# K and V products packed into earlier weight steps, staged in four slots, with the rope sums on GpSimd and a reordered end of the FFN

## What was changed

K and V units 10 to 15 run in steps 12 to 15 instead of 12 to 17, two of them in steps 12 and 14. From unit 9 on, rotated K and V are staged in four slots each of the raw weight buffer, which is free by then. GpSimd adds all rope sums. The barrier behind the first block no longer waits for the stores from the slots; the FFN's transfer queue does. The FFN's first input statistics come a step earlier. At the end of the FFN, four subtractions go from GpSimd to VectorE, the last sequence's transposition gets a bank of its own and comes ahead of query unit 3, and query unit 4 is computed ahead of the barrier, in a bank shared by all three blocks.

```diff
+        shared = bank(root, "shared", [P, 512], F32)
...
-                U_DVE = 11
-                T_IN = NT
+                T_IN = NT - 1
+                U_RAW = 9
+                KV_AT = {11: (9,), 12: (10, 11), 13: (12,), 14: (13, 14), 15: (15,), 16: (), 17: ()}
+
+                def kv_units(t):
+                    return KV_AT.get(t, (t - KV0,) if t >= KV0 else ())
+
+                def k_store(u):
+                    return k_rot[:, :] if u < U_RAW else raw1[:, u % 4 * HALF:(u % 4 + 1) * HALF]
+
+                def v_store(u):
+                    return v_out[:, :] if u < U_RAW else raw1[:, C * 512 + u % 4 * 512:C * 512 + (u % 4 + 1) * 512]
+
+                def k_free(eng, u):
+                    if u < U_RAW:
+                        need(eng, s_kst, 16 * u)
+                    else:
+                        need(eng, s_kslot[u % 4], 16 * ((u - U_RAW) // 4))
...
                 # transfers, first block
-                    sp.wait_ge(s_kst, 16 * UNITS)
-                    sp.wait_ge(s_vst, 16 * UNITS)
+                    sp.wait_ge(s_kst, 16 * U_RAW)
+                    sp.wait_ge(s_vst, 16 * U_RAW)
...
                 # GpSimd, first block
+                        for u in kv_units(t):
                             pool.wait_ge(s_kswap, u + 1)
                             need(pool, s_krot, u)
                             pool.tensor_tensor(by_seq(k_t2[:, :]), by_seq(k_swap[:, :]), over_seqs(sin_t), ALU.mult).then_inc(s_kt2, 1)
                             pool.wait_ge(s_kt2, u + 1)
                             pool.wait_ge(s_kt1, u + 1)
-                            if u < U_DVE:
-                                need(pool, s_kst, 16 * u)
-                                pool.tensor_tensor(k_rot[:, :], k_t1[:, :], k_t2[:, :], ALU.add).then_inc(s_krot, 1)
+                            k_free(pool, u)
+                            pool.tensor_tensor(k_store(u), k_t1[:, :], k_t2[:, :], ALU.add).then_inc(s_krot, 1)
...
                 # VectorE, first block
-                            if u >= U_DVE:
-                                dve.wait_ge(s_kt1, u + 1)
-                                dve.wait_ge(s_kt2, u + 1)
-                                dve.wait_ge(s_kst, 16 * u)
-                                dve.tensor_tensor(k_rot[:, :], k_t1[:, :], k_t2[:, :], ALU.add).then_inc(s_krot, 1)
...
                 # TensorE, first block: K and V of the step's first unit, then the tile's transposes, then
+                        for u in todo[1:]:
+                            k_unit(u)
+                            v_unit(u)
...
                 # transfers, FFN
+                    for u in range(UNITS - 4, UNITS):
+                        sp.wait_ge(s_kslot[u % 4], 16 * ((u - U_RAW) // 4 + 1))
+                        sp.wait_ge(s_vslot[u % 4], 16 * ((u - U_RAW) // 4 + 1))
...
                 # VectorE, end of the FFN (wo_first_lo was GpSimd's)
                     rotate(dve, 0, 0, 0)
+                    wo_first_lo(0)
+                    wo_first_lo(1)
                     cos_part(dve, 1, b_u[1])
                     rotate(dve, 1, 0, 1)
                     residual(B - 1)
+                    wo_first_lo(2)
+                    wo_first_lo(3)
...
                 # ScalarE, end of the FFN
                     output_norm(B - 1)
+                    output_lo(B - 2)
+                    output_hi(B - 1)
                     swap(act, 2, b_u[2])
-                    output_lo(B - 2)
+                    output_lo(B - 1)
                     swap(act, 3, b_u[3])
-                    output_hi(B - 1)
-                    output_lo(B - 1)
...
                 # TensorE, end of the FFN (the last sequence is transposed into the bank bd)
                     output_rest(B - 2)
-                    queries_first(3)
                     transpose_output(B - 1)
                     output_rest(B - 1)
+                    queries_first(3)
+                    pe.wait_ge(s_n2lo, B)
+                    queries(pe, 4, b_u[2], 1, 0, 1)
...
                 # TensorE, attention
-                queries(pe, *UNIT_4)
                 run_steps(pe, step)
```

More of the change, by code:

```diff
@@ L317, in build @@
                 w_rs = alloc(st, "w_rs", [P, 3, NB], F32)
-                bk = bank(st, "a_bk", [P, 512], F32)
+                bk = shared
                 bv = bank(st, "a_bv", [P, 512], F32)
@@ L346, in build @@
                 s_kst, s_vst = sem("s_kst"), sem("s_vst")
+                s_kslot, s_vslot = ([sem(f"{n}{i}") for i in range(4)] for n in ("s_kslot", "s_vslot"))
                 s_xT, s_xhi, s_xrem, s_xlo = (sem(n) for n in ("s_xT", "s_xhi", "s_xrem", "s_xlo"))
@@ L360, in build, with v_free @@
                 W0 = 1
-                U_DVE = 11
-                T_IN = NT
+                T_IN = NT - 1
[12 more added lines that the diff above has]
+                        need(eng, s_kslot[u % 4], 16 * ((u - U_RAW) // 4))
+                def v_free(eng, u):
+                    if u < U_RAW:
+                        need(eng, s_vst, 16 * u)
+                    else:
+                        need(eng, s_vslot[u % 4], 16 * ((u - U_RAW) // 4))
                 K_SPLIT_AT = (2, 4, 6, 8)
@@ L431, in _ @@
                             load_kv(1)
-                        u = t - KV0
-                        if 0 <= u < UNITS:
+                        for u in kv_units(t):
                             sp.wait_ge(s_krot, u + 1)
                             g, half = 4 * (u // 8) + (u % 8) // 2, u % 2
-                            sp.dma_start(kt_dram[g, :, half * HALF:(half + 1) * HALF], k_rot[:, :]).then_inc(s_kst, 16)
+                            sp.dma_start(kt_dram[g, :, half * HALF:(half + 1) * HALF], k_store(u))\
+                              .then_inc(s_kst if u < U_RAW else s_kslot[u % 4], 16)
                             sp.wait_ge(s_vev, u + 1)
-                            sp.dma_start(v_dram[u % 8, :, (u // 8) * 512:(u // 8 + 1) * 512], v_out[:, :]).then_inc(s_vst, 16)
-                    sp.wait_ge(s_kst, 16 * UNITS)
-                    sp.wait_ge(s_vst, 16 * UNITS)
+                            sp.dma_start(v_dram[u % 8, :, (u // 8) * 512:(u // 8 + 1) * 512], v_store(u))\
+                              .then_inc(s_vst if u < U_RAW else s_vslot[u % 4], 16)
+                    sp.wait_ge(s_kst, 16 * U_RAW)
+                    sp.wait_ge(s_vst, 16 * U_RAW)
                 @blk.gpsimd
@@ L576, in _ @@
                             magnitudes(t - W0 + 1)
[L577 to L581, removed]
+                        if t - KV0 in K_SPLIT_AT:
+                            k_head(K_SPLIT_AT.index(t - KV0))
+                        for u in kv_units(t):
                             act.wait_ge(s_kmm, u + 1)
@@ L589, in _ @@
                             act.wait_ge(s_vmm, u + 1)
-                            need(act, s_vst, 16 * u)
-                            act.activation(v_out[:, :], b_v(u)[:, :], ACT.Copy).then_inc(s_vev, 1)
+                            v_free(act, u)
+                            act.activation(v_store(u), b_v(u)[:, :], ACT.Copy).then_inc(s_vev, 1)
                             if u == 7:
                                 split_v(1)
-                        if t == T_IN + 1:
-                            input_norm(act, 1)
+                        if t in (T_IN, T_IN + 1):
+                            input_norm(act, t - T_IN)
                 @blk.vector
@@ L684, in _ @@
                     for t in range(STEPS):
-                        b2, b3, u, w = t - 2, t - 3, t - KV0, t - W0
+                        b2, b3, w = t - 2, t - 3, t - W0
                         if t == T_IN:
@@ L741, in _ @@
                             dve.tensor_tensor(by_seq(k_t1[:, :]), by_seq(b_k[u % 2][:, :]), over_seqs(cos_t), ALU.mult).then_inc(s_kt1, 1)
-                            if u >= U_DVE:
-                                dve.wait_ge(s_kt1, u + 1)
-                                dve.wait_ge(s_kt2, u + 1)
-                                dve.wait_ge(s_kst, 16 * u)
-                                dve.tensor_tensor(k_rot[:, :], k_t1[:, :], k_t2[:, :], ALU.add).then_inc(s_krot, 1)
                             if u == 7:
                                 split_v_lo(1)
-                        if u in K_SPLIT_AT:
-                            k_head_lo(K_SPLIT_AT.index(u))
+                        if t - KV0 in K_SPLIT_AT:
+                            k_head_lo(K_SPLIT_AT.index(t - KV0))
                         if t == 3:
@@ L758, in _, with k_unit, v_unit @@
                 def _(pe):
+                    def k_unit(u):
+                        u8, c8 = u % 8, u // 8
+                        pe.wait_ge(s_klo, C if c8 == 0 else C + u8 // 2 + 1)
+                        pe.wait_ge(s_ctlo, B)
+                        need(pe, s_kt1, u - 1)
+                        cols = slice((u8 // 2) * P, (u8 // 2 + 1) * P)
+                        toks = slice((u8 % 2) * HALF, (u8 % 2 + 1) * HALF)
+                        for c in range(C):
```

(40 more changed lines are left out.)

## The computation

```python
x = x + tanh(g_xattn[0]) * L0_xattn(ctx, ctx, layernorm(x))       # one head, softmax over the context
x = x + tanh(g_ffn[0])   * L0_ffn(layernorm(x), w_gate, w_up, w_down)
x = x + tanh(g_xattn[1]) * L1_xattn(layernorm(x), ctx, ctx, mask, wq, wk, wv, wo)
x = x + tanh(g_ffn[1])   * L1_ffn(layernorm(x), ...)               # base product and low-rank experts

def L0_ffn(x, w_gate, w_up, w_down):     # inputs rounded in blocks of 32: x to fp6, weights to fp4
    inter = silu(mx(x, 3) @ mx(w_gate, 1).T) * (mx(x, 3) @ mx(w_up, 1).T)
    return mx(inter, 3) @ mx(w_down, 1).T

def L1_xattn(query, key, value, mask, wq, wk, wv, wo):             # 32 query heads, 8 key heads, 128 wide
    q, k, v = rope(heads(query @ wq)), rope(heads(key @ wk)), heads(value @ wv)
    w = softmax(where(mask, q @ k.T / sqrt(128), -1e9))
    return (w @ v) @ wo
```

## Where the time went without the edit

| What | Value |
|---|---|
| Median of 3 runs | 848.76 us (847.76 to 848.91) |
| Profiled execution | 849.85 us, span 848.0 us |
| Busy: TensorE, VectorE, ScalarE, GpSimd | 760.3, 643.3, 460.8, 331.2 us |
| Stretch 134 to 158 us: TensorE, VectorE, GpSimd busy | 15.59, 23.01, 12.70 us |
| Stretch 158 to 178 us: TensorE, VectorE, GpSimd busy | 13.19, 11.49, 6.87 us |
| Stretch 320 to 780 us: TensorE, VectorE busy | 455.89, 347.30 us of 460 |
| Rope sum of K on GpSimd, 11 times | median 1600 ns (1261 to 1625) |
| Rope sum of K on VectorE, 5 times | median 693 ns (692 to 3041) |

### Profiler output for the unedited kernel

The page is one execution under the profiler, slowest core; times in us unless marked ns, Lnnn a source line. Parts: engine busy times, 40 slices in busy tenths (PEclk is TensorE's granted clock), DMA queues, the critical chain, the costliest instruction groups (busy, mean ns, idle before and its releaser), DMA issues.

```text
span 848.0 us, 12563 instructions
## 1 busy us (share of the span) xinstructions
PE 760.3 (90%) x3896; PEld 601.3 (71%) x3904; DVE 643.3 (76%) x1210; ACT 460.8 (54%) x1161; POOL 331.2 (39%) x298
## 2 busy tenths in 40 slices
PE   3799996765777978999999999999999999998998
PEld 2677774542434557888888888888888888887875
DVE  5999999837887646777777777777778778767755
ACT  4456644433444746666666656657666666554420
POOL 2456576416666733333323332233322332333320
PEclk9699999879988989999999999999999999999999
DMA  8634332152000022113103103103103102200002
GB/s 294 224 124 150 115 116 96 62 167 82 1 2 0 1 76 74 52 26 87 50 14 88 49 12 96 41 13 112 37 0 111 37 6 58 51 0 1 1 1 100
DMA packets 52245, 55.70 MB, mean 66 GB/s; under 512 B 7576, under 2 KB 33304, under 8 KB 52192
## 3 DMA queue, kind: packets, MB, share of 16 engines
q1 hardware_dynamic: 52192, 55.09, 20.7%
HBM read 44.59 MB, written 10.49 MB: 65 GB/s over the span
## 4 chain that ended last, share of the span: by engine, by line
PE 58%; DVE 2%; issue 1%; ACT 1%; POOL 1%; POOLq 0%; ACTq 0%
PE c_o L183 7%; PE c_o L184 7%; PE c_o L185 7%; PE c_q L183 7%; PE c_q L185 7%; PE c_q L184 7%; PE c_s L1590 6%; PE c_pt L1597 3%; PE c_ot L183 2%; PE c_ot L184 2%; PE c_ot L185 2%; PE c_o L1718 0%; DVE stats L213 0%; PE c_q L1671 0%; DVE x_res L1453 0%
## 5 line engine op out<-in xcount | busy, mean ns | idle before, releaser
L1303 POOL TENSOR_TENSOR pn<-pr,rinv 128x512 f32<-128x512 f32 x64 | 66.6, 1041 | 325.7 <-DVE rinv L1434 325.7
L1343 ACT ACTIVATE pr<-sc_m,nmax 128x128 f32<-128x128 f32 x256 | 99.7, 391 | 84.5 <-DVE nmax L1429 84.5
L183 PE MATMUL c_q<-xT_hi,split 128*128 128x512 f32 x240 | 101.0, 421 | 1.8 <-PEq L829 1.8
L185 PE MATMUL c_q<-xT_hi,split 128*128 128x512 f32 x240 | 95.4, 398 | 0.0
L184 PE MATMUL c_q<-xT_lo,split 128*128 128x512 f32 x240 | 94.5, 394 | 0.0
L155 DVE TENSOR_TENSOR r_cos<-c_q,tab 128x512 f32<-128x512 f32 x60 | 41.5, 691 | 61.8 <-ACT r_swap L145 61.8
L150 POOL TENSOR_TENSOR r_sin<-r_swap,tab 128x512 f32<-128x512 f32 x64 | 82.7, 1292 | 8.9 <-ACT r_swap L145 8.2
L1361 ACT ACTIVATE oT_hi<-c_ot 128x512 fp32r<-128x512 f32 x64 | 38.3, 598 | 82.2 <-PE c_ot L185 82.0
L1590 PEld LDWEIGHTS c_s<-raw 128*128 128x128 f32 x512 | 66.6, 191 | 5.3
L1089 PE MATMUL b_gu<-wguT,x_qT 128*128 128x512 bf16 (+1 forms) x185 | 46.8, 410 | 25.8 <-DVE inter L921 16.7
L1590 PE MATMUL c_s<-raw 128*128 128x128 f32 x512 | 67.4, 274 | 0.0
(11 more groups left out here) (285 smaller groups left out, 2100.5 us busy)
## 6 DMA issues: line engine op xcount, KB each, us to landing
raw<-in_L_xattn_wq_dram SPq DMA_DIRECT2D x32, 256.0 KB, 4.0
wo_raw<-in_L_xattn_wo_dram SPq DMA_DIRECT2D x28, 256.0 KB, 2.7
kt_scratch<-k_rot SPq DMA_DIRECT2D x16, 256.0 KB, 2.1
v_scratch<-v_out SPq DMA_DIRECT2D x16, 256.0 KB, 2.7
raw<-kt_scratch SPq DMA_DIRECT2D x8, 512.0 KB, 3.7
raw<-v_scratch SPq DMA_DIRECT2D x8, 512.0 KB, 5.1
raw<-in_L_ffn_w_down_dram SPq DMA_DIRECT2D x8, 344.0 KB, 3.9
raw<-in_L_ffn_w_gate_dram SPq DMA_DIRECT2D x10, 256.0 KB, 4.2
```

What stands on the lines that cost most here:

```text
L183: pe.matmul(out_ap, lhs[0], rhs[0], start=start, stop=False)
L185: return pe.matmul(out_ap, lhs[1], rhs[0], start=False, stop=stop)
L1303: pool.tensor_tensor(pn[:, :, :], pr[:, :, :], rinv[:, :].unsqueeze(2).broadcast_to([P, R, S]), ALU.mult).then_inc(s_nrm, 1)
L1343: last = act.activation(pr[:, h, :], sc_m[:, h, :], ACT.Exp, bias=nmax[:, 1, h:h + 1], scale=L1_SCALE, accum_out=rsum[:, h:h + 1])
```

## Timing with the edit

The edit saved 1.1% of the run time.

The changed kernel takes 840.17 us (median of 4 runs, 838.41 to 840.65) against 848.84 us before (median of 4, 847.76 to 849.77): 8.7 us less, ratio 0.9893, 95% interval 0.9879 to 0.9908. The profiled executions have spans of 838.2 and 848.0 us, 9.8 us apart.

What follows compares the result with a forecast made beforehand. Attention keeps TensorE busy for nearly all its span, so earlier release should come through whole: 7.5 us (first block) plus 4.5 (end of FFN) make 12, 848.8 - 12 = 836.8, rounded to 837; range 832 to 843, faster 0.93.

Steps and rivals of the forecast that it cites:

- First block, 7.5 us forecast: End of the first block: K and V products and store waits leave the path before the FFN; net about 7.5 us.
- the 9.2 us between the last weight copy and the FFN: End of the first block: up to 9.2 us free, from last weight tile (172.0) to TensorE's FFN start (181.2).
- 2.5 to 3 us for each double step: First block: VectorE's second cosine product waits for GpSimd's sum of the first unit, costing 2.5 to 3 us per double step.
- 4.5 us back: First block: VectorE regains about 4.5 us from dropped rope sums and earlier input statistics.
- End of the FFN, 4.5 us forecast: FFN end: query product ahead of barrier, last batch in its own bank; scores start at about 309, not 313.5: 4.5 us.
- for the clock it took off 0.2 us: Whole kernel: 836.8 rounded to 837, since TensorE's clock may lose part of the gain after longer idle stretches.
- The rival: Double steps: GpSimd paces them, weight tiles slip 5 us each, moved query product delays third rotation; about 851 us; slower 0.04.
- That the moved query product would eat the gain at the end of the FFN: Rival's second half, FFN end: the moved query product delays the third rotation, so that gain is eaten too; slower 0.04.

## Review

### Why the prediction was right, and its terms too large

**The main cause.** The kernel became 8.7 us faster because the first block ends about 6 us sooner and the query product that stood between the FFN's barrier and the scores now runs ahead of that barrier. Measured from VectorE's scaling of the last gate and up tile, up to which VectorE's work is the same in both kernels, the FFN starts after 49.74 us instead of 55.81. Before, the last weight copy was done at 171.98 us and the FFN started at 181.23, because the last K and V products, the copy of V and the landing of its store came behind that tile. Now it starts 0.31 us after the last weight copy. With the first block's part alone the kernel took 841.4 us against 849.0, with the part at the end of the FFN alone 845.9, and each part alone gave its own stretch the length that it has in the changed kernel (49.74 and 27.0 us).

**What of the first block's change carries it.** No single part does. All figures here are from that scaling to the FFN's first instruction. With one K and V unit a step and the barrier behind the stores, the sums on GpSimd with earlier input statistics and slots leave 53.92 us. Freeing the barrier from there makes it 50.78. Packing instead makes it 49.70, and packing with the barrier free 49.74. So packing and the freed barrier remove the same wait, and beside the other each is worth little: 1.0 us for packing, nothing for the barrier. Even that 1.0 us did not show in the whole time: one unit a step with the barrier free took 838.1 us, 2.1 less than the changed kernel; its trace is 4.2 us shorter behind the FFN's first instruction, in code that is the same, and 1.6 of these are TensorE's clock at query unit 3. The sums on GpSimd are needed for it: with units 11 to 15 added on VectorE in the packed block the stretch is 53.70 us, 4.0 us longer. A packed block ends with the weight tiles, those wait for VectorE, and there one sum beside a GpSimd operation took 3.04 us after a wait of 0.75; it makes 3.8 of the 4.0 us.

**The forecast's terms.** It said 12 us less, 837 us: 7.5 us from the first block and 4.5 from the end of the FFN. Measured are 840.2 us, inside its range of 832 to 843. Both places and both mechanisms were right, each was worth less than forecast, and attention passed the gain on whole (534.5 and 534.7 us from the first scores to the end). Below, a double step is one of the two steps that take two K and V units.

- *First block, 7.5 us forecast, 6.1 measured.* The forecast freed the 9.2 us between the last weight copy and the FFN, and they did go (0.31 us is left). Against them it set 2.5 to 3 us for each double step and 4.5 us back, which makes a delay of the weight tiles of 0.5 to 1.5 us and a net gain of 7.7 to 8.7; it wrote 7.5, a delay of 1.7. Measured is a delay of 2.9 us (last copy at 174.88 instead of 171.98), and this is the mis-sized term. The first double step cost 2.7 us on VectorE (11.55 us instead of 8.84), as forecast. The step behind it gave 3.5 us back, since its rope sum of 3.04 us was gone (8.94 instead of 12.46), and the last steps gave 1.3. But the second double step grew by 5.0 us (12.46 instead of 7.46). Of that 1.1 us is the input statistics, moved there from the next step; the other 3.9 stand against the 2.5 to 3 forecast. They hold the wait of 2.03 us for GpSimd's sum, and the forecast missed that VectorE's rounding of the weights now meets GpSimd's scaling of the next tile: 3.92 us instead of 1.59, of which 1.0 is made up, since the next operation of the rounding is no longer stretched (1.59 us instead of 2.55).
- *End of the FFN, 4.5 us forecast, 2.6 measured.* With the query product ahead of the barrier, the stretch from query unit 0 to the first scores went from 29.56 to 26.97 us. The forecast kept TensorE's time for query unit 3, and for the clock it took off 0.2 us, by rounding 836.8 to 837. But unit 3 now stands behind the last transposition, which comes after 1.72 us of idling, and in four of the six kernels profiled with this end most of its products started 0.43 us apart (granted clock 0.51 in the changed kernel), with 27.0 us for the stretch. In the two others they kept to 0.23 us (granted clock 1.00), and the stretch took 25.4 us, 4.2 less than before: nearly the forecast. So the clock cost 1.6 us. In the kernel before, most of the query product behind the barrier ran at a granted clock of 0.50; where the clock fell in the new order, the slow products were moved rather than removed. What decided the clock stays open: the two kernels where it held differ from each other in the packing and in the stores before the barrier. Unit 3 back ahead of the transposition, with the rest of the new order kept, was not tried.
- *The FFN between the two, nothing forecast, 1.3 us less in the profiled executions.* Its order is the same in all eight profiled kernels, and it took 100.2 to 104.0 us there, so one profile of each kernel does not show 1.3 us to be a gain. Nor does it exclude one: the three kernels whose first block ends behind the K and V products and their stores have the three longest FFNs (102.7 to 104.0 us, against 100.2 to 101.6 in the other five), for a reason not found. Whole times of two kernels 2 or 3 us apart do not rank them here.

**The rival** that GpSimd would pace the double steps, each slipping by 5 us, came about in the second of them alone (5.0 us, 1.1 of it the input statistics); with the step between them giving 3.5 us back, the 9.2 us behind the weight tiles were larger than all that it cost. That the moved query product would eat the gain at the end of the FFN did not come true: the stretch became 2.6 us shorter.

### What to carry to other kernels

When several changes aim at one wait, look at the two-by-two of them: here the kernels with packing, with a barrier free of stores, or with both had the first block end 4.2, 3.1 and 4.2 us earlier than the kernel with neither, so with one done the other was worth 1 us or nothing. Price a wait that is taken off the end of a block against the next one behind it, here the weight copies, and against how much the moved work delays those. To compare variants, measure from a point ahead of which they do the same to the next barrier. Among three kernels with the same packed block that was steady to 0.04 us here, while whole times of one kernel moved by 1.3 to 6.7 us. It is not free of TensorE's clock either: two kernels with the same unpacked block were 0.86 us apart when the clock rose later in one.

### What the runs showed of the hardware

- A VectorE operation that met a GpSimd operation did not merely run slower; it ended as if it had waited for GpSimd and then run. The rounding operation began at 149.05 us, 0.04 us after GpSimd's scaling, which ended at 149.01 + 2.51 = 151.52; it ended at 152.97, 1.45 us later, against 1.59 us for it alone. In the kernel before, the next operation of the rounding began at 150.38 us beside a GpSimd product that ended at 151.48, and it too ended 1.45 us later, at 152.93. The page "SBUF — State Buffer" of the Trainium skill, section "SBUF: two separate sides", says that a VectorE operation with two SBUF inputs and a GpSimd operation that reads SBUF share a pair of ports under a lock, held for the whole instruction. This trace agrees: 3.92 us is about 2.47 of waiting and 1.45 of work. Taking one VectorE operation out of that place (the rope sum of 3.04 us) let another step into it, in the packed block (3.92 us) and with one unit a step (3.78 and 3.92 us).
- TensorE's granted clock fell to 0.51 (1.2 GHz) for 295.80 to 299.20 us of the changed kernel. In the 3.60 us before query unit 3 it had been busy for 1.20. In the kernel whose barrier waits for the stores it was busy for 1.22 us in the 3.60 before the same products, and the clock stayed at 1.00 (2.4 GHz). So what the engine did just before does not tell the two apart, and the traces do not show what does. The fall cost 1.6 us there.
- Executions of one kernel differ in this too: with the barrier behind the stores, the slowest of four took 840.27 us at a mean granted clock of 0.963, the three others 835.98 to 838.39 us at 0.969 to 0.971. A difference of a few microseconds between two variants may come from the clock and not from what was changed.
